# Softmax sums of an axial attention kernel, written by head and position into 128 columns of PSUM instead of 512

### What is the reference?

```python
q, k, v = heads(xf @ Wq) * SCALE, heads(xf @ Wk), heads(xf @ Wv)   # (64 rows, 8 heads, 128, 32)
dots = jnp.einsum('bhid,bhjd->bhij', q, k)
attn = jax.nn.softmax(dots, axis=-1)
out = jnp.einsum('bhij,bhjd->bhid', attn, v).transpose(0, 2, 1, 3).reshape(64, 128, 256)
gates = jax.nn.sigmoid(xf @ Wg + bg)
return x + (out * gates @ Wo + bo)
```

### What does the change do?

The block of twos becomes four blocks of 128x32, each with twos in a single column k and zeros elsewhere. For each combination k a product with block k adds the sums of that combination to row k of its quadrant, accumulated in the first 128 columns of `sum_ps`; the other rows get zeros added. VectorE turns these 128 columns and takes the reciprocals of four columns of each of the four blocks. The second transpose reads the inverses in another order and still writes 128x512. The blocks are filled at the start of the kernel.

```diff
-        twos = sb("twos", [P, DIM_HEAD])
+        sum_cols = sb("sum_cols", [P, PAIR * HG, DIM_HEAD])
...
-            nc.vector.memset(twos[:], 2.0)
+            nc.vector.memset(sum_cols[:], 0.0).then_inc(sum_cols_rdy, 1)
...
+            dve.wait_ge(sum_cols_rdy, 1)
+            for k in range(PAIR * HG):
+                done = nc.vector.memset(sum_cols[:, k, k:k + 1], 2.0)
+            done.then_inc(sum_cols_rdy, 1)
...
             def invert(pair):
                 dve.wait_ge(sums_done, pair + 1)
-                nc.vector.transpose(sum_t[:].rearrange("p n d -> p (n d)"),
-                                    sum_ps[:].rearrange("p g t -> p (g t)")).then_inc(sums_turned, 1)
+                nc.vector.transpose(sum_t[:].rearrange("p c d -> p (c d)"), sum_ps[:, 0, 0:P]).then_inc(
+                    sums_turned, 1)
                 dve.wait_ge(sums_turned, pair + 1)
-                nc.vector.reciprocal(inv_t[:], sum_t[:, :, 0]).then_inc(sums_inverted, 1)
+                nc.vector.reciprocal(inv_t[:], sum_t[:, :, 0:PAIR * HG].rearrange("p c k -> p k c")).then_inc(
+                    sums_inverted, 1)
...
                 nc.vector.transpose(sum_ps[:].rearrange("p g t -> p (g t)"),
-                                    inv_t[:].rearrange("p (n a) -> p n a", a=1).to_broadcast(
+                                    inv_t[:].rearrange("p k (c a) -> p (k c) a", a=1).to_broadcast(
                                         [P, SUM_BLOCKS, DIM_HEAD])).then_inc(inverses_back, 1)
...
-                for r in range(QUADS):
-                    q = slice(r * DIM_HEAD, (r + 1) * DIM_HEAD)
-                    done = nc.tensor.matmul(sum_ps[q].rearrange("p g t -> p (g t)"), twos[:],
-                                            probs[:, pb, r].rearrange("p k t -> p (k t)"), start=True, stop=True)
+                for k in range(PAIR * HG):
+                    for r in range(QUADS):
+                        q = slice(r * DIM_HEAD, (r + 1) * DIM_HEAD)
+                        done = nc.tensor.matmul(sum_ps[q, 0, 0:P], sum_cols[:, k], probs[:, pb, r, k],
+                                                start=k == 0, stop=k == PAIR * HG - 1)
```

More of the change, by code:

```diff
@@ L120, in axial_attention @@
         probs = sb("probs", [P, 2, QUADS, PAIR * HG, P])
-        sum_t = sb("sum_t", [P, SUM_BLOCKS, DIM_HEAD])
-        inv_t = sb("inv_t", [P, SUM_BLOCKS])
+        sum_t = sb("sum_t", [P, QUADS, DIM_HEAD])
+        inv_t = sb("inv_t", [P, PAIR * HG, QUADS])
         gated = sb("gated", [P, HG, PT])
@@ L185, in axial_attention @@
         max_ps = sem("max_ps")
+        sum_cols_rdy = sem("sum_cols_rdy")
         negmax_sb = sem("negmax_sb")
```

### What did one profiled run look like?

The page is one execution under the profiler, slowest core; times in us unless marked ns, Lnnn a source line. Parts: engine busy times, 40 slices in busy tenths (PEclk is TensorE's granted clock), DMA queues, the critical chain, the costliest instruction groups (busy, mean ns, idle before and its releaser), DMA issues.

```text
span 325.1 us, 9807 instructions
## 1 busy us (share of the span) xinstructions
PE 298.9 (92%) x3754; PEld 212.6 (65%) x3754; DVE 242.7 (75%) x474; ACT 199.3 (61%) x324; POOL 196.7 (61%) x186
## 2 busy tenths in 40 slices
PE   2667888999999999999999999999999999999873
PEld 1556656576767676776667676767676767666552
DVE  2498977696878878786869686869687786666874
ACT  0102568676767677776768676767676777765340
POOL 7004589778694949495868586776859473444000
PEclk9997999999999999999999999999999999999999
DMA  5950086617474666657483829292938475665701
GB/s 171 293 141 0 3 218 153 149 31 177 104 177 119 149 143 144 146 122 169 97 182 87 199 65 205 63 204 63 203 85 181 111 163 131 140 155 117 178 18 32
DMA packets 36582, 42.99 MB, mean 132 GB/s; under 512 B 5392, under 2 KB 22416, under 8 KB 36560
## 3 DMA queue, kind: packets, MB, share of 16 engines
q1 hardware_dynamic: 34672, 40.65, 54.4%
q0 software_dynamic: 480, 1.31, 1.5%
q10 hardware_dynamic: 1408, 0.72, 0.8%
HBM read 4.92 MB, written 4.19 MB: 28 GB/s over the span
## 4 chain that ended last, share of the span: by engine, by line
PE 78%; DVE 8%; POOL 6%; DMA 3%; issue 3%; ACT 1%; SPq 0%; DVEq 0%; POOLq 0%
PE work_a L876 14%; PE work_b L876 13%; PE attn_ps L977 10%; PE attn_ps L986 9%; PE score_ps L948 9%; PE sum_ps L960 9%; PE score_ps L924 6%; DMA x_sb<-in_x 3%; PE score_ps L940 3%; PE work_a L863 2%; DVE ch_stats L635 2%; POOL stack L268 2%; POOL qk_part L385 1%; POOL ln_rstd L360 1%; PE score_ps L835 1%
## 5 line engine op out<-in xcount | busy, mean ns | idle before, releaser
L385 POOL TENSOR_TENSOR qk_part<-qk,qk_part 128x512 f16<-128x512 f32 x60 | 69.7, 1163 | 70.4 <-ACT qk_part L465 70.4
L686 DVE TENSOR_REDUCE row_max<-score_ps 128x8 bf16<-128x1024 f32 x64 | 77.9, 1219 | 40.5 <-PE score_ps L924 40.5
L489 ACT ACTIVATE probs<-score_ps,exp_scale 128x1024 f32<-128x1024 f32 x64 | 67.9, 1113 | 9.2 <-PE score_ps L948 9.2
L465 ACT CAST qk_part<-qk 128x512 f16<-128x512 f32 x60 | 37.7, 633 | 0.0
L986 PE MATMUL attn_ps<-wo_sb,og 128*128 128x128 f32 x240 | 34.7, 288 | 0.0
L977 PE MATMUL attn_ps<-probs,v_sb 128*32 128x128 f32 x1024 | 34.6, 276 | 0.0
L948 PE MATMUL score_ps<-stack 128*128 128x128 f16 x512 | 34.2, 220 | 0.0
L700 DVE SCALAR_TENSOR_TENSOR gated<-gate_t,attn_ps 128x512 f32<-128x512 f32 x32 | 22.0, 688 | 16.2 <-PE attn_ps L977 15.0
L960 PE MATMUL sum_ps<-probs,twos 128*32 128x512 f32 x256 | 34.1, 605 | 0.0
L461 ACT COPY qk<-work_b 128x512 f32<-128x512 f32 x30 | 17.6, 586 | 25.4 <-PE work_b L876 25.4
L986 PEld LDWEIGHTS attn_ps<-wo_sb,og 128*128 128x128 f32 x240 | 29.0, 191 | 3.1
(11 more groups left out here) (145 smaller groups left out, 621.5 us busy)
## 6 DMA issues: line engine op xcount, KB each, us to landing
stack<-qk_part SPq DMA_DIRECT2D x246, 128.0 KB, 2.4
out<-y_sb SPq DMA_DIRECT2D x32, 128.0 KB, 1.9
x_sb<-in_x SPq DMA_DIRECT2D x7, 512.0 KB, 8.4
stack<-qk_part POOLq DMA_DIRECT2D x10, 128.0 KB, 3.7
x_sb<-in_x SPq DMA_DIRECT2D x2, 256.0 KB, 5.9
w_sb<-in_L_conv_Wkv ACTq DMA_DIRECT2D x1, 256.0 KB, 7.6
w_sb<-in_L_conv_Wq ACTq DMA_DIRECT2D x1, 128.0 KB, 6.5
w_sb<-in_L_conv_Wg ACTq DMA_DIRECT2D x1, 128.0 KB, 7.1
```

The costliest lines, as they stand in the source:

```text
L385: nc.gpsimd.tensor_tensor(qk_part[:, b, 2 * j + 1, g], qk[:, g, j], qk_part[:, b, 2 * j, g], ALU.subtract).then_inc(qk_lo, 1)
L465: nc.scalar.copy(qk_part[:, b, 2 * j, g], qk[:, g, j]).then_inc(qk_hi, 1)
L489: nc.scalar.activation(probs[:, pb, HALVES[half]], score_ps[:, HALVES[half]], ACT.Exp, scale=exp_scale[:, 1:2]).then_inc(probs_sb, 1)
L686: nc.vector.reduce_max(row_max[:, quads, 0:PAIR * HG], score_ps[:, quads], AX.X).then_inc(max_sb, 1)
```

### What were the times without the change?

| quantity | value |
|---|---|
| time, median of 3 runs | 328.26 us (326.8 to 329.18) |
| the profiled execution's own time | 326.83 us |
| its span in the trace | 325.1 us |
| TensorE matmul busy | 298.9 us (92% of the span) |
| VectorE busy | 242.7 us (75%) |
| ScalarE / GpSimd busy | 199.3 / 196.7 us (61% / 61%) |
| sums, TensorE line 960, 256 instructions | 34.1 us, 605 ns mean of one |
| first transpose, VectorE line 690, 32 times | 22.6 us, 706 ns mean |
| reciprocal, VectorE line 693, between 100 and 250 us | 254 ns mean |
| second transpose, VectorE line 705, 32 times | 22.7 us, 710 ns mean |

### What happened to the run time?

The edit hardly moved the run time (+0.33%).

The changed kernel took 328.66 us (median of 20 runs, 327.54 to 330.03) against 327.69 us of the kernel before in the same comparison (20 runs, 326.49 to 329.18). The ratio is 1.0033, with a 95% interval of 1.0017 to 1.0049: slower by 0.97 us, and between 0.6 and 1.6 us by the interval (327.69 times 0.0017 and 0.0049). The profiled execution of the changed kernel took 328.09 us, with a span of 326.4 us in the trace; before, the span was 325.1 us.

A forecast was written before the change was run, and what follows sets the result against it. The prediction took TensorE to set the pace where the change acts, so VectorE's work counts only where TensorE or the end waits for it. It summed 328.26 - 0.1 + 0.3 to about 328.4 us, range 326.2 to 331.0.

The forecast's parts named there:

- That VectorE's saving would buy nothing: VectorE's first transpose: about 0.45 us less per pair, some 14 us over 32 pairs, nearly all of it slack.
- That the new sum block would take as long as the attention block: TensorE's sums: 32 short instructions take 1.01 us like the attention product, against 1.00 us; +0.3 us over 32 pairs.
- That nothing else on TensorE would move: TensorE outside the sums: same columns in all, and no term for any other block.
- That the last pair would gain 0.1 us: Last pair: gating at 319.06 us could start no earlier than the attention product's end, 318.93 us; gain 0.1 us.
- The strongest way to slower: TensorE's sums: 24 added instructions or four accumulations prevent overlap; 0.12 us per pair, +3.8 us, 332.2 us; slower by over 1%: 0.15.
- The sum: Whole kernel: 328.26 - 0.1 + 0.3, about 328.4 us; chance of within 1% 0.74.

### Why was the prediction right, and where a term was off?

The changed kernel is slower by 0.33% (0.17 to 0.49%). The main cause that the traces show is the shorter products on TensorE, which in the loop waits for nothing: a sum block of 32 instructions with 128 moving columns takes 1,011 ns, where 8 instructions with 512 columns took 996 ns. In 29 of the 32 pairs the next block started later by that much, 15.2 ns, which is 0.44 us; in the other three, in the drain, TensorE then had to wait for VectorE's row maximum (0.37 us before, 0.35 us after), and the next product came no more than 2 ns later. With those 16 short products alone and VectorE's work as before, the block took the same 1,011 ns. With the short transpose alone and the 4 long products, a loop step took 17,199.9 ns, exactly as before the change.

- **That VectorE's saving would buy nothing.** It held. Of VectorE's busy time 12.6 us went (the forecast was 14; the short transpose took 306 ns, not 250). The gating that waits for the attention product stood idle 7.7 us longer in all, and the kernel with this part alone was level with the kernel before (ratio 0.999, 0.9966 to 1.0014).
- **That the new sum block would take as long as the attention block.** It held: both take 1,011 ns. The term was sized 0.3 us from two durations that the chain of waits gives to 0.01 us; in ns it was 15 instead of 10 per pair, 0.44 us in all.
- **That nothing else on TensorE would move.** This is what was left out. The projections of `xt`, untouched by the change, took 17 ns more per step of two pairs, so that 0.63 us in all had come in by 291 us. The sign and size of this vary: +23 ns with the short products alone, -4 ns with them in the loop alone, 0 with the short transpose alone. It isn't the place of the tiles in SBUF: the kernel with the short products alone moves none and has the 23 ns, and the one with the short transpose alone moves some tiles (not those that the projections read) and has 0. What it is stays open.
- **That the last pair would gain 0.1 us.** This step failed. It took the transpose to hold the gating up at the last pair by 0.1 us, from the gating's start at 319.06 us and the end of the attention product at 318.93 us. But the gating began 1.19 us after the start of the attention product both before and after the change, although the transpose ahead of it took 0.40 us less. What was missed is the time between the end of the product and the gating: 0.13 us in both kernels (318.93 to 319.06 us, and 319.99 to 320.12 us), as long as the gain was to be. The gain there was nothing.
- **The strongest way to slower,** 24 more instructions or the accumulation breaking the overlap at 0.12 us per pair: it didn't come. The added instructions cost an eighth of that, and 16 short products without any accumulation cost just the same.
- **The sum.** +0.97 us was measured, where +0.14 was forecast against the 328.26 us of the first three runs (328.4 us; its two terms, -0.1 and +0.3, give 328.5). That the time would be all but unchanged was forecast for the right reason. That 328.66 us lies so near 328.4 us is in part luck: the kernel before came out 0.57 us faster in the comparison than in its first three runs, and of the larger cost one term was too small, the gain at the end didn't come, and the projections were in no term. By the traces 0.63 us are shown, and they come with the short products: +0.70 us with them alone, 0.00 us with the short transpose alone. The profiled execution of the changed kernel lost 0.43 us more to a late copy and 0.20 us to the clock at the end, in single executions that can't be taken for the median. That the copy comes late isn't shown to belong to the change: the kernel with the short transpose alone, with TensorE's program as before, lost 0.72 us to it, and the one with the short products alone, with a longer program, 0.07 us. Some 0.3 us of the median stay without a shown cause; they are inside the interval, which reaches down to 0.6 us.

The 15 ns can be read from the starts of the instructions in one sum block. Four start about 7 ns apart, one for each quadrant, then the next four. Distances in ns between the first instructions of successive groups of four, and then to the next block (before in the loop, changed at 91.90 us):

```
before:   453 543
changed:  133 109 110 109 109 109 110 222
```

There are six more such changes of group, and 15.2 / 6 is 2.5 ns for each, as an average of the difference. "TensorE: Matmul & The Clock Gate" of the Trainium skill, in its section "Back-to-back issue gap", puts the gap between isolated matmuls at the full clock at the time of the moving columns plus 2.5 ns. The trace's 2.5 ns for each further group is of that size, but for groups of four in four quadrants and in an unbroken stream; that it is the same cost isn't shown.

### What carries over to other kernels?

Before work is taken off an engine, look for the engine that waits for it: where TensorE is busy throughout, VectorE's 12.6 us fewer bought nothing. Splitting long products into short ones is cheap as long as the quadrants overlap, 15 ns for 24 more instructions, but on the engine that sets the pace it is paid in full. And a block that has the form of the new one, measured in the same trace, gives its price to a few ns; read it in ns where it is multiplied by 32, and check a supposed gain at the end against the other input of the same instruction.

### What did the runs show of the hardware?

A copy's issue can be slow beside an instruction load. SyncE's queue issues a stack copy in 0.60 us as a rule. From 60 us on, ten issues of stack copies took over 1.3 us in the traces of before and after, and each began within 0.55 us of the start of a 16 KB load of the instruction queue, by the records of the DMA packets. Ahead of 60 us there were four more, of which two had such a load beside them. And a load alone isn't enough: before the change one began at 294.54 us, and the issue that began 0.02 us later took 0.59 us. The chain of waits of the changed kernel shows the last of them (SPq, then start us, us):

```profile
301.03 0.61 SPq L269
301.64 0.04 issue
301.69 1.67 SPq L269
303.35 0.04 issue
303.39 0.60 SPq L269
```

and the DMA view of that same kernel from 301.5 to 303.3 us has the load (queue, packets, MB, share):

```profile
q1 hardware_dynamic: 168, 0.25, 61.5%
q8 instruction: 1, 0.02, 4.6%
```

The 16 copies of the last step are issued one behind the other, and TensorE started the scores 0.43 us late. "Runtime: NRT & Kernel Launch" of the Trainium skill, section "Instruction fetch mechanics", says that instructions are fetched in 16 KiB blocks and that crossing into the next block is mostly hidden. The traces agree on the size, and TensorE shows no gap from 256 to 291 us, in the straight code, where four loads fall in each of the two kernels. Beside such loads, though, copies of another queue were issued late, and TensorE waited for the last of them; that the load is what delays them is the likely reading and wasn't tested by itself. The changed kernel had 18 such loads and the one before 15, but with the short transpose alone, at 15 loads, one fell at 304.71 us, upon the last copy, where the kernel before had its nearest loads at 294.54 and 307.03 us. So the times of the loads aren't fixed by the length of TensorE's program. How often an execution of either kernel meets such a load in its last step is open, as each kernel has one trace.
